# Twenty-two small loads made four, and a new order of steps, in an early-fusion attention and mixture-of-experts kernel

### What is the reference?

```python
pooled = x.reshape(B, 12, 14, 16, 14, 16).sum(axis=(3, 5))
h = einsum('bcij,ce->bije', pooled, channel_weights).reshape(B, 196, 192)
h = concatenate([h, txt], axis=1)                    # 324 tokens of 192
x = layernorm(h)
xn = ln(x, ln1_g, ln1_b)
ao = windowed_softmax_attention(xn @ qkv_w + qkv_b) @ proj_w + proj_b   # 12 heads, window 64
q2, k2, v2 = xn @ ssm_qkv_w + ssm_qkv_b; q2, k2 = elu(q2) + 1.0001, elu(k2) + 1.0001
so = ln(causal_linear_attention(q2 * scale, k2, v2) @ ssm_out_w + ssm_out_b, ssm_ln_g, ssm_ln_b)
x2 = x + (ao + so) @ out_w + out_b
h = h + x2 + gelu(ln(x2, lnm_g, lnm_b) @ mlp_w1 + mlp_b1) @ mlp_w2 + mlp_b2
xt = layernorm(h)
scores, idx = top_k(xt @ Wg + bg, 2)
y = gelu(xt @ W1[e] + b1[e]) @ W2[e] + b2[e]         # all 8 experts e
out = h + sum over the two chosen e of score_e * y_e
```

### What was edited?

On the host, the biases that lie along partitions are stacked into one array of 128 x 22, those that lie along the free dimension into one row, the three norm scales into one row, and the channel weights are laid as the chip wants them. In the kernel four loads fetch them; the transpose and the copy of the bias columns are gone. The loads of the scales, formerly the last of that queue, are one load behind three others. All four lists of steps are replaced.

```diff
             def first_loads():
-                for c in range(GC):
-                    act.dma_start(cwrep[c * 2 * NP:(c + 1) * 2 * NP, :, :],
-                                  cw.rearrange("(g c) d -> c g d", c=GC)[c:c + 1, :, :].to_broadcast((2 * NP, 3, D))).then_inc(cw_loaded, 16)
-                for at, b in ((bv, qkv_b[2 * D:3 * D]), (bv + D, sqkv_b[2 * D:3 * D]), (bsout, sout_b), (bout, out_b), (bm2, mlp_b2), (bgate, bg)):
-                    act.dma_start(brow32[0:33:32, at:at + b.shape[0]], row(b, 2)).then_inc(rows_loaded, 16)
...
-                act.dma_start(colrows[8:8 + NJ, :], mlp_b1.rearrange("(j p) -> j p", p=128)).then_inc(colrows_loaded, 16)
...
-                act.dma_start(gains[:, 0, :], row(ln1_g, P)).then_inc(gain_loaded[0], 16)
-                act.dma_start(gains[:, 1, :], row(sln_g, P)).then_inc(gain_loaded[1], 16)
-                act.dma_start(gains[:, 2, :], row(lnm_g, P)).then_inc(gain_loaded[2], 16)
-
-            def columns():
-                act.wait_ge(cols_full, 1)
-                A(cols[:, :], samples[1].bank[3][:, 0:NCR], ACT.Copy).then_inc(cols_ready, 1)
-                act.wait_ge(cols_ready, 1)
...
+                act.dma_start(cwrep[:, :, :].rearrange("q g d -> q (g d)"),
+                              cw[:, None, :, :].rearrange("c o g d -> c o (g d)").to_broadcast((GC, 2 * NP, 3 * D))).then_inc(cw_loaded, 16)
+                act.dma_start(brow32[0:33:32, :], row(rows_in, 2)).then_inc(rows_loaded, 16)
+                act.dma_start(cols[:, :], columns_in).then_inc(cols_loaded, 16)
+                act.dma_start(gains[:, :, :].rearrange("p k d -> p (k d)"), row(gains_in, P)).then_inc(gains_loaded, 16)
```

```diff
-            def turn_columns():
-                pe.wait_ge(setup, NSETUP)
-                pe.wait_ge(colrows_loaded, 16 * NCOLROWS)
-                nc.tensor.transpose(samples[1].bank[3][:, 0:NCR], colrows[:, :], ident[0:NCR, 0:NCR]).then_inc(cols_full, 1)
```

The lists, cut to the parts around the splits of the weights (ScalarE, then GpSimd):

```diff
-                "0.tk.0 0.wh.0 0.eA.0 0.ex.0 0.wh.1 0.ex.1 0.sh.0 0.hi.0 0.sh.1 0.hi.1 0.ex.2 0.wh.2 0.ex.3 0.sh.2 1.tk.0 0.va.0 0.va.1 "
...
-                "1.sh.2 1.va.0 1.sh.3 1.va.1 1.va.2 1.sk.0 0.se.0 1.ep.0 0.ep.1 1.oe.0 0.oe.1 1.hi.2 1.hi.3 0.se.1 1.se.0 0.wh.3 0.wh.4 "
-                "0.ep.2 0.wh.5 1.ep.1 0.oe.2 1.oe.1 0.wh.6 0.cut.1 0.cut.2 0.cut.3 1.se.1 0.se.2 0.eA.1 0.cut.4 0.cut.5 1.ep.2 0.eA.2 1.oe.2 "
...
+                "0.tk.0 0.wh.0 0.eA.0 0.ex.0 0.wh.1 0.wh.2 0.ex.1 0.sh.0 0.hi.0 0.sh.1 0.hi.1 0.ex.2 0.wh.3 0.ex.3 1.tk.0 0.sh.2 0.va.0 "
+                "0.va.1 0.sh.3 0.va.2 0.sk.0 0.cut.0 0.cut.1 1.eA.0 0.ep.0 1.ex.0 0.oe.0 0.hi.2 0.hi.3 1.ex.1 1.hi.0 0.cut.2 0.wh.4 0.cut.3 "
+                "1.sh.0 0.wh.5 1.hi.1 1.sh.1 0.se.0 1.ex.2 1.ex.3 1.sh.2 1.va.0 1.sh.3 1.va.1 1.va.2 1.sk.0 0.ep.1 0.oe.1 1.ep.0 0.se.1 "
...
-                "0.bs.0 0.rs.0 0.wl.1 0.wl.2 0.bs.1 1.rs.0 1.sl.0 0.sl.0 0.sl.1 1.sl.1 1.sl.2 1.sl.3 0.sl.2 0.sl.3 0.wl.3 0.wl.4 0.wl.5 "
+                "0.bs.0 0.rs.0 0.wl.1 0.sl.0 0.wl.2 0.sl.1 0.wl.3 0.bs.1 1.rs.0 1.sl.0 0.sl.2 1.sl.1 1.sl.2 1.sl.3 0.sl.3 0.wl.4 0.wl.5 "
```

More of the change, by code:

```diff
@@ L6, with early_fusion_moe_kernel @@
 PAD_ROWS = 128
[L9 to L12, removed]
+def early_fusion_moe_kernel(nc, x, txt, cw, qkv_w, proj_w, sqkv_w, sout_w, out_w, mlp_w1, mlp_w2,
+                            Wg, W1, b1, W2, b2, columns_in, rows_in, gains_in, out):
     fp32 = mybir.dt.float32
@@ L30, in early_fusion_moe_kernel @@
     S, C, IMG, _ = x.shape
-    D = cw.shape[1]
+    D = cw.shape[2]
     KP = 16
@@ L127, in early_fusion_moe_kernel @@
         before = sb("before", [P, P], fp16)
-        colrows = sb("colrows", [NCR, 128])
         cols = sb("cols", [128, NCR])
@@ L471, in early_fusion_moe_kernel @@
         setup = sem("setup")
-        rows_loaded, colrows_loaded, cols_full, cols_ready = sem("rows_loaded"), sem("colrows_loaded"), sem("cols_full"), sem("cols_ready")
+        rows_loaded, cols_loaded = sem("rows_loaded"), sem("cols_loaded")
         sums_ready = sem("sums_ready")
@@ L476, in early_fusion_moe_kernel @@
         biases_in = [sem(f"biases_in{g}_") for g in range(len(BIAS_GROUPS))]
-        gain_loaded = [sem(f"gain_loaded{k}_") for k in range(3)]
+        gains_loaded = sem("gains_loaded")
         cw_loaded = sem("cw_loaded")
@@ L535, in early_fusion_moe_kernel @@
         NSETUP_PATCH, NSETUP = 1 + 2 * GC, 65
-        NCOLROWS, NROWS = 15, 6
         def slot_xT(k):
@@ L743, in split_bias_rows @@
             def split_bias_rows():
-                pool.wait_ge(rows_loaded, 16 * NROWS)
+                pool.wait_ge(rows_loaded, 16)
                 pool.tensor_copy(brow[0:1, :], brow32[0:1, :]).then_inc(brow_steps, 1)
@@ L845, in tok @@
                 if g == 0 and s.n == 0:
-                    pe.wait_ge(cw_loaded, 16 * GC)
+                    pe.wait_ge(cw_loaded, 16)
                 pe.wait_ge(s.patch_ready, g + 1)
@@ L1079, in sum_ @@
                 ins.then_inc(s.fullsem(("so", r)), 1)
-            def turn_columns():
-                pe.wait_ge(setup, NSETUP)
-                pe.wait_ge(colrows_loaded, 16 * NCOLROWS)
-                nc.tensor.transpose(samples[1].bank[3][:, 0:NCR], colrows[:, :], ident[0:NCR, 0:NCR]).then_inc(cols_full, 1)
-            def after(n, name, k):
-                if (n, name, k) == (0, "tok", 2):
-                    turn_columns()
             run_steps("pe", dict(
@@ L1092, in _ @@
                 oT=lambda s, r: turned(s, ("o", r), ("o_T", r)), soT=lambda s, k: turned(s, ("so", k), ("so_T", k)),
-                proj=proj, so2=so2, outb=outb, out=out_, hid=hid, yeb=yeb, sec=sec, gate=gate_scores), after)
+                proj=proj, so2=so2, outb=outb, out=out_, hid=hid, yeb=yeb, sec=sec, gate=gate_scores))
             def places():
@@ L1229, in eA @@
                     return
+                if s.n == 0 and k == 0:
+                    act.wait_ge(cols_loaded, 16)
                 if k == 3:
@@ L1299, in first_loads @@
[L1299 to L1305, removed]
@@ L1313, in first_loads @@
-                act.dma_start(colrows[NCR - 1:NCR, :].rearrange("o (a d) -> o a d", a=2),
-                              row(lnm_b[DA:D])[:, None, :].to_broadcast((1, 2, DB))).then_inc(colrows_loaded, 16)
-                act.dma_start(gains[:, 0, :], row(ln1_g, P)).then_inc(gain_loaded[0], 16)
-                act.dma_start(gains[:, 1, :], row(sln_g, P)).then_inc(gain_loaded[1], 16)
-                act.dma_start(gains[:, 2, :], row(lnm_g, P)).then_inc(gain_loaded[2], 16)
-            def columns():
-                act.wait_ge(cols_full, 1)
-                A(cols[:, :], samples[1].bank[3][:, 0:NCR], ACT.Copy).then_inc(cols_ready, 1)
-                act.wait_ge(cols_ready, 1)
@@ L1324, in after @@
-            def after(n, name, k):
-                if (n, name, k) == (0, "tk", 0):
-                    columns()
+                act.dma_start(cwrep[:, :, :].rearrange("q g d -> q (g d)"),
+                              cw[:, None, :, :].rearrange("c o g d -> c o (g d)").to_broadcast((GC, 2 * NP, 3 * D))).then_inc(cw_loaded, 16)
+                act.dma_start(brow32[0:33:32, :], row(rows_in, 2)).then_inc(rows_loaded, 16)
+                act.dma_start(cols[:, :], columns_in).then_inc(cols_loaded, 16)
@@ L1333, in _ @@
                 oe=lambda s, r: summed(s, ("o", r)), se=lambda s, k: summed(s, ("so", k)),
-                hxs=lambda s, _: save_hx(s, "x2"), hxf=lambda s, _: save_hx(s, "ye")), after)
+                hxs=lambda s, _: save_hx(s, "x2"), hxf=lambda s, _: save_hx(s, "ye")))
             def slots_T(i):
@@ L1413, in cen @@
                 g = {0: 0, 2: 1, 3: 2}[k]
-                dve.wait_ge(gain_loaded[g], 16)
+                if k == 0:
+                    dve.wait_ge(gains_loaded, 16)
                 for t in range(T):
@@ L1548, in column_sums @@
             def column_sums():
+                dve.wait_ge(cols_loaded, 16)
                 V.tensor_scalar(bneg[:, :], bqk[:, 4:8], -1.0, None, ALU.mult)
@@ L1688, in _, with laid_out @@
                 next(further, None)
-_INS = ['x', 'txt', 'L0_tok_channel_weights', 'L0_attn_ln1_g', 'L0_attn_ln1_b', 'L0_attn_attn_qkv_w', 'L0_attn_attn_qkv_b',
-        'L0_attn_attn_proj_w', 'L0_attn_attn_proj_b', 'L0_attn_ssm_qkv_w', 'L0_attn_ssm_qkv_b', 'L0_attn_ssm_out_w',
-        'L0_attn_ssm_out_b', 'L0_attn_ssm_ln_g', 'L0_attn_ssm_ln_b', 'L0_attn_out_w', 'L0_attn_out_b', 'L0_attn_mlp_w1',
-        'L0_attn_mlp_b1', 'L0_attn_mlp_w2', 'L0_attn_mlp_b2', 'L0_attn_lnm_g', 'L0_attn_lnm_b',
-        'L0_ffn_Wg', 'L0_ffn_bg', 'L0_ffn_W1', 'L0_ffn_b1', 'L0_ffn_W2', 'L0_ffn_b2']
+_INS = ['x', 'txt', 'L0_tok_channel_weights', 'L0_attn_attn_qkv_w', 'L0_attn_attn_proj_w', 'L0_attn_ssm_qkv_w', 'L0_attn_ssm_out_w',
+        'L0_attn_out_w', 'L0_attn_mlp_w1', 'L0_attn_mlp_w2', 'L0_ffn_Wg', 'L0_ffn_W1', 'L0_ffn_b1', 'L0_ffn_W2', 'L0_ffn_b2']
+def laid_out(inputs):
+    import numpy as _np
+    of = {name: _np.asarray(inputs["L0_attn_" + name]) for name in
```

(21 more changed lines are left out.)

### Where does the old version spend its time?

How to read it: one execution, slowest core, us unless ns; L and a number is a source line. 1 busy time by engine, 2 the same in 40 slices (tenths; PEclk the granted TensorE clock), 3 DMA queues, 4 the chain that set the end, 5 groups by cost and what they waited for, 6 DMA issues and landing times.

```text
span 312.4 us, 7939 instructions; the slowest of 8 cores (299.3 to 312.4 us)
## 1 busy us (share of the span) xinstructions
PE 241.0 (77%) x3137; PEld 179.8 (58%) x3137; DVE 196.3 (63%) x498; ACT 133.8 (43%) x269; POOL 97.7 (31%) x135
## 2 busy tenths in 40 slices
PE   0334898999989788698999788542987999899930
PEld 0213356646866666474547455441986998788920
DVE  1645985287378287956756768778785476677400
ACT  0022362471432745341644676500554647357710
POOL 6880351060002430101000101105255575577441
PEclk9999999999999999957557999955798999799995
DMA  7999208000005605314250844221123243244354
GB/s 157 239 219 248 55 5 179 2 0 4 2 2 146 189 18 165 108 29 132 90 176 12 232 114 128 84 65 36 35 43 49 48 60 49 41 58 58 36 40 64
DMA packets 20153, 26.70 MB, mean 85 GB/s; under 512 B 2280, under 2 KB 15308, under 8 KB 20116
## 3 DMA queue, kind: packets, MB, share of 16 engines
q1 hardware_dynamic: 15700, 21.00, 25.7%
q0 software_dynamic: 3536, 4.63, 10.6%
q10 hardware_dynamic: 880, 0.55, 0.9%
HBM read 22.62 MB, written 4.05 MB: 85 GB/s over the span
## 4 chain that ended last, share of the span: by engine, by line
PE 54%; DVE 15%; DMA 8%; issue 7%; ACT 6%; ACTq 4%; POOL 2%; SPq 1%; another core or an unknown queue 0%; POOLq 0%; DVEq 0%
PE banks L1171 9%; PE banks L1148 8%; PE banks L836 3%; PE banks L902 3%; DMA colrows<-in_L_attn_lnm_b_dram 3%; DVE wexps L1541 3%; PE banks L871 2%; PE banks L893 2%; PE banks L882 2%; PE banks L867 2%; DVE select L1602 2%; DMA wm_in<-in_L_attn_mlp_w_dram 2%; PE banks L1010 2%; PE banks L978 2%; PE banks L919 2%
## 5 line engine op out<-in xcount | busy, mean ns | idle before, releaser
L716 POOL TENSOR_TENSOR rstd<-spread,mhalf 108x3 f32<-108x3 f32 (+1 forms) x8 | 8.3, 1040 | 84.9 <-DVE spread L1410 82.8
L1663 DVE TENSOR_TENSOR he<-he,he 128x384 f16<-128x384 f32 x36 | 19.7, 557 | 22.8 <-ACT he L1351 22.6
L1171 PE MATMUL banks<-wexps,he 128*128 (+1 forms) x324 | 32.8, 260 | 0.0
L1209 ACT ACTIVATE wexps<-stage 128x768 f16<-128x768 f32 (+1 forms) x32 | 23.3, 764 | 16.8 <-DMA stage<-in_L_ffn_W_dram 12.3
L1171 PEld LDWEIGHTS banks<-wexps,he 128*128 128x128 f16 x324 | 27.6, 103 | 2.7 <-issue 0.2
L769 POOL DMA_INDIRECT xg<-z_rows,row_in x18 | 19.1, 1062 | 28.7 <-DVE row_in L1613 26.0
L1541 DVE TENSOR_TENSOR wexps<-stage,wexps 128x576 f16<-128x576 f32 (+2 forms) x32 | 26.4, 847 | 0.3
L1350 ACT ACTIVATE he<-banks 128x384 f32<-128x384 f32 x36 | 17.8, 494 | 16.0 <-PE banks L1148 11.0
L778 POOL DMA_INDIRECT out_dram<-yg,row_out x9 | 17.4, 1931 | 12.4 <-issue 8.2
L849 PE MATMUL banks<-cwrep,prob 112*108 112x192 f32 (+1 forms) x24 | 8.0, 484 | 15.7 <-DMA cwrep<-tok_channel_weights_dram 13.0
L836 PE MATMUL banks<-diag,xn 108*64 108x108 f32 (+1 forms) x108 | 14.4, 362 | 6.4 <-DVE diag L1427 4.5
(11 more groups left out here) (255 smaller groups left out, 535.4 us busy)
## 6 DMA issues: line engine op xcount, KB each, us to landing
xin<-in_x_dram SPq DMA_DIRECT2D x12, 392.0 KB, 13.8
stage<-in_L_ffn_W_dram SPq DMA_DIRECT2D x16, 288.0 KB, 3.5
stage<-in_L_ffn_W_dram SPq DMA_DIRECT2D x8, 384.0 KB, 3.9
stage<-in_L_ffn_W_dram SPq DMA_DIRECT2D x16, 192.0 KB, 3.5
z_rows<-z SPq DMA_DIRECT2D x2, 324.0 KB
wm_in<-in_L_attn_mlp_w_dram SPq DMA_DIRECT2D x1, 576.0 KB, 6.3
other_out<-no_rows SPq DMA_DIRECT2D x1, 576.0 KB, 5.2
out_dram<-hx SPq DMA_DIRECT2D x2, 243.0 KB
```

What stands on the lines that cost most here:

```text
L1171: ins = mm(o, he16[i % NHB][:, a, j // 3, j % 3, :], w[:, b, j * D:(j + 1) * D], start=False, stop=(j == NJ - 1 and m == 2))
L1209: A(dst[0], stage[m % NSLOT][:, 0:n], ACT.Copy).then_inc(split_hi, 1)
L1663: V.tensor_tensor(he16[i % NHB][:, 1, half], he[i % NHB][:, half], he16[i % NHB][:, 0, half], ALU.subtract)\
```

### How fast was the old version?

| what | value |
|---|---|
| time, median of 3 runs | 315.73 us (312.45 to 315.9) |
| profiled execution, its time | 314.18 us |
| its span, slowest core (3) | 312.4 us |
| spans of the cores | 299.3 to 312.4 us |
| PE / DVE / ACT / POOL busy | 77% / 63% / 43% / 31% |
| mean granted clock, core 3 | 0.895 |
| DMA share of 16 engines, 0 to 20 us | 0.92 |

### Did it help?

The edit saved 4.0% of the run time.

The changed kernel took 302.43 us (median of 5 runs, 300.31 to 306.21), the kernel before 314.23 us in the same comparison (312.45 to 315.9): a ratio of 0.9604, 95% interval 0.9553 to 0.9654. The forecast was 311.5 us with a range of 305 to 317. Ratios leave out runs in which one die was over 1% longer than the other at a lower clock, or which took over 1.5% more than the fastest run of the same kernel.

The account below looks back on a forecast made before the run. TensorE was taken to bound the block, so an order wins only from its gaps. Start 2.0, late MLP weights 1.3 and order 1.0 sum to 4.3 us: 311.5 us from 315.73 us, range 305 to 317 us.

Parts of the forecast that it names:

- The start: Kernel start: four loads take bias columns off the chain of waits, normed tokens begin at 23.40 not 25.91 us; 2.0 us gained.
- the small 0.5 us: At the start: taken off the 2.5 us gain because the scales, loaded earlier, share full DMA engines with the first image.
- The late MLP weights: At 97.60 us: the 5.53 us load leaves the chain as first weights are split earlier; TensorE's 1.29 us idle goes, 1.3 us.
- The order: Attention block, 100 to 180 us: new step order wins only from TensorE's idle gaps (5.9 and 3.5 us); given 1 us.
- The way to the other side: Sample 1 reaches its gate later, clock about 0.7 for a further 20 us: costs 6 us or more, ends at 322.5 us.

### Why was the prediction wrong?

The forecast was 4.3 us faster. The direction was right; the time fell by 12 us and lies outside the range. The main cause of the outcome is the new order of the steps, and in it the granted TensorE clock: with the old loads and the new lists alone the kernel took 301.25 us (ratio 0.9554), and the time that the median core spent at 1.2 GHz (half clock) in the attention block, from 60 us on, fell from 32.3 to 3.8 us. TensorE did the block's same matmuls in 11.8 us less busy time and idled 2.6 us less; together these are the 14.4 us by which the block ended earlier. That it is the clock and not only the waits was tested by adding 3.9 us of waiting to the changed kernel at about 140 us: the clock fell on all cores and the block ended 11.4 us later, 8.5 us of them busy time, the kernel at 312.62 us. At 0.33 to 0.44 us lost for each us at half clock, as cores of one kernel with and without the fall show, the 28.5 us that the lists kept at full clock are worth 9 to 13 us. Cores of this kernel and of the kernel before with about the same 20 us at half clock end the block 3.5 us apart, and that is what the new order gains without the clock.

**The start, forecast as 2.0 us gained.** Its mechanism was right for the bias columns, which left the chain of waits. The step that failed is the small 0.5 us allowed for the loads sharing the DMA engines, and it was allowed for the wrong load, the scales. The last half image of sample 0 was pooled at 21.84 us on core 3 instead of 16.17, the first scores came 2.6 us later on the median core, and with the loads changed alone the kernel took 318.6 us against 314.7. The cause was a load that the forecast left out: the channel weights in one transfer with an outermost extent of 4, which ran on 4 DMA engines. The last half image was complete on twelve engines at 15.6 us and on the last four only at 20.8 us. With the channel weights in four transfers of 28 rows, 14 engines each, the tokens were back at 19.8 us (from 24.6) and the kernel took 299.26 us. There the start is 1.5 us faster than with the old loads and the same lists, so the 2.0 us forecast for the rest were nearly right. Two smaller readings were off as well. The normed tokens were taken to begin when the reciprocal root ends, but after the change they began at 28.62 us, while it ran until 29.92 us; what waits for the root is the next step. And the root was priced at its old 1.36 us, but it took 2.33 us in the kernel after, where it overlaps VectorE's split of the weights.

**The late MLP weights, forecast as 1.3 us.** The 5.53 us load did leave the chain, but with the weight splits moved early and nothing else, the kernel took 315.57 us, ratio 0.9985 (0.9933 to 1.0037). The step that failed is that a wait removed is time gained. TensorE idled 2.4 us less in the block, but it was busy for 2.7 us more, with 6 us more at half clock, so that nothing was left.

**The order, forecast as 1 us.** This is the step that failed by most, and the way it failed is plain. Only TensorE's idle time was counted as what an order could win, 9.4 us between 100 and 180 us, and the granted clock of 0.69 between 140 and 180 us was taken as given, even as something that denser work would pay back. It was the other way round: at 0.69 over 40 us some 25 us passed at half clock, and that was the larger part to be won. The new order kept the clock up, and with it went some 11 of the 14.4 us.

**The way to the other side**, a clock of about 0.7 for a further 20 us, named the mechanism that decided, but it went in the favour of the change. It was priced at 6 us or more, and the 322.5 us beside it don't follow from that (315.73 + 6 is 321.7). At 0.7, 20 us hold 12 us at half clock, which at 0.33 to 0.44 us each cost 4 to 5 us.

What stays open is which steps of the new lists keep the clock. The amount of waiting alone doesn't decide it. With the new order and the old loads TensorE idled 14.8 us in the block and had 3.8 us at half clock; with the old order and only the weight splits moved early it idled 15.0 us and had 38.3 us. The windows of the kernel before on core 3 (stretch, length, busy time and count of TensorE, its weight loads, VectorE, ScalarE and GpSimd, then clock, DMA share, GB/s) show TensorE less busy in two stretches, and the clock falls in the second:

```profile
123.00:127.00 4.00, 2.77 (x76) 2.15 (x75) 2.48 (x6) 3.37 (x7) 0.00 (x0) 1.00 0.26 94
127.00:131.00 4.00, 3.83 (x68) 2.44 (x61) 3.86 (x8) 0.31 (x1) 0.00 (x0) 1.00 0.32 87
131.00:135.00 4.00, 2.78 (x14) 2.04 (x14) 2.58 (x13) 1.42 (x2) 0.85 (x1) 0.90 0.59 163
135.00:139.00 4.00, 4.00 (x32) 3.01 (x32) 2.00 (x4) 1.75 (x5) 0.00 (x0) 0.50 0.00 0
```

Those of the kernel after, same core, show one dip, and no fall behind it:

```profile
127.00:131.00 4.00, 4.00 (x68) 3.06 (x67) 3.59 (x17) 0.97 (x1) 0.85 (x1) 1.00 0.01 2
131.00:135.00 4.00, 4.00 (x70) 2.95 (x73) 3.63 (x8) 1.83 (x4) 0.00 (x0) 1.00 0.46 122
135.00:139.00 4.00, 3.27 (x87) 2.29 (x79) 3.81 (x7) 1.85 (x3) 0.00 (x0) 1.00 0.87 227
139.00:143.00 4.00, 2.14 (x27) 1.27 (x20) 3.18 (x11) 2.55 (x6) 0.85 (x1) 1.00 0.40 119
```

On core 7 of the same kernel the clock fell right behind such a dip, at 143.5 us. That sample 0 now runs ahead, so that one sample's matmuls cover the other's chains of small steps, fits this, but it is only argued: no run changed TensorE's list by itself. Moving only the weight splits early is ruled out. Filling three waits of each sample in the kernel before with matmuls that compute nothing wasn't enough either: 28.7 us at half clock were left, and it took 317.63 us.

### What carries over to other kernels?

Where the granted clock is below 1.00 in a stretch in which TensorE is nearly always busy, count half of the time at half clock as an upper bound of what an order that keeps the clock could win, beside the idle time; here the rate was 0.33 to 0.44 us per us. A wait taken away can gain nothing when the clock still falls, as with the weight splits moved early. Read it core by core: in one kernel some cores keep the clock and some don't, and the difference between them prices it without any experiment, if they began their work at the same time. When loads are merged, look at the outermost extent of the merged transfer, not only at the number of transfers and bytes, above all when it shares the engines with something that the start waits for.

### What did the runs show of the hardware?

The clock fell in the kernel before though TensorE had no long gap ahead of it: between 118 and 134 us on core 3 the waits that the profile names are four, 3.2 us in all:

```profile
PE banks L901 <- DVE xn L1416: 1.4, 1, 1.4
PE banks L978 <- DVE both L1512: 1.0, 1, 1.0
PE banks L840 <- DVE both L1512: 0.6, 1, 0.6
PE banks L1021 <- ACT prob L1271: 0.2, 1, 0.2
```

The Trainium skill, "TensorE: Matmul & The Clock Gate", section "Part 1: The HAM clock gate (the "warmup" mystery)", puts the halving and the release down to how busy the array has lately been. That agrees with the wait of 3.9 us added to the changed kernel: TensorE was busy for 0.66 us of the 4 us from 139 to 143, and the clock was at 0.50 in the next 4. Nor is the fall fixed by the program. In three kernels with the new lists, which differ only in the small loads at the start, core 7 of the first, 3 and 6 of the second and 0 and 6 of the third spent about 20 us at half clock, and the 19 other cores at most 5.2 us. The kernel after stands near the edge, and since the slowest of eight cores sets the time, one unlucky core costs 6 of the 14 us that the median core gained: core 7 had 301.5 us where the median core had 295.5.

A load can be held up by four DMA engines alone. With the channel weights in one transfer, twelve engines had finished the last half image at 15.6 us and the other four took until 20.8 us (median core); with the same bytes in four transfers of 28 rows all were done at 16.2 us.
